# Pacing the first head's loads and moving the expert's first residues in a gated cross-attention and expert kernel

**Profiler page.** One profiled execution on the slowest core, in us unless ns is written; L12 is line 12 of the kernel. 1 busy time (PEld: TensorE's weight loads), 2 busy tenths in 40 slices (PEclk: granted clock), 3 DMA queues, 4 the chain that ended last, 5 costly groups with the idle time before them and its releaser, 6 DMA issues.

```text
span 2073.1 us, 37051 instructions
## 1 busy us (share of the span) xinstructions
PE 2043.7 (99%) x14148; PEld 1636.1 (79%) x14148; DVE 1484.7 (72%) x2315; ACT 1174.2 (57%) x2085; POOL 921.7 (44%) x894
## 2 busy tenths in 40 slices
PE   9998999999999999999999999899999999999999
PEld 8886877777777777777777777788888888888887
DVE  6443459999999999999999994455555646555554
ACT  3222258999999999999999993322222222222222
POOL 1111227787878787878787885550100101001010
PEclk9999999999999999999999999999999999999999
DMA  8567368556565665565556635962543434435241
GB/s 302 205 241 254 139 209 218 162 128 169 145 173 150 177 183 152 131 165 157 168 152 181 176 94 178 351 227 94 161 140 121 153 101 158 132 122 168 92 137 57
DMA packets 161185, 343.27 MB, mean 166 GB/s; under 512 B 17138, under 2 KB 49906, under 8 KB 158962
## 3 DMA queue, kind: packets, MB, share of 16 engines
q1 hardware_dynamic: 125698, 273.79, 44.8%
q10 hardware_dynamic: 35312, 67.11, 8.8%
HBM read 265.34 MB, written 75.50 MB: 164 GB/s over the span
## 4 chain that ended last, share of the span: by engine, by line
PE 94%; DVE 2%; DMA 1%; ACT 1%; POOL 1%; issue 1%; SPq 0%; ACTq 0%; DVEq 0%; POOLq 0%
PE bank L1167 22%; PE bank L1296 17%; PE bank L1311 16%; PE bank L1079 12%; PE bank L1182 11%; PE bank L1064 11%; PE bank L1241 4%; DMA q_scr<-qk_out 1%; PE bank L1259 1%; PE bank L1121 1%; DMA xin<-x 0%; DVE xs L851 0%; ACT xs L575 0%; DVE stats L813 0%; POOL y_hl L494 0%
## 5 line engine op out<-in xcount | busy, mean ns | idle before, releaser
L851 DVE CUSTOM_DVE_ANT_0 xs<-bank,bias_sb 128x1024 f32<-128x1024 f32 x512 | 609.8, 1220 | 30.8 <-PE bank L1079 30.4
L575 ACT ACTIVATE xs<-xs,exp_bias 128x1024 f32<-128x1024 f32 x512 | 582.4, 1144 | 13.4 <-DVE exp_bias L851 13.3
L480 POOL TENSOR_SCALAR xs<-xs,inv_sum 128x1024 f32<-128x1024 f32 x512 | 570.4, 1128 | 25.2
L1167 PEld LDWEIGHTS bank<-ident,xs 128*128 128x128 f32 x4096 | 467.6, 140 | 104.6 <-issue 44.6
L1167 PE MATMUL bank<-ident,xs 128*128 128x128 f32 x4096 | 536.2, 274 | 6.5 <-DVE qk_out L833 2.4
L764 ACT ACTIVATE h_full<-bank,b_sb 128x512 f32<-128x512 f32 x128 | 88.1, 688 | 516.4 <-PE bank L1296 516.4
L912 DVE COPY probsT<-bank 128x512 f32<-128x512 f32 x512 | 334.5, 685 | 21.5 <-PE bank L1167 21.5
L1079 PE MATMUL bank<-pack 128*128 128x512 f32 x1024 | 347.3, 430 | 0.0
L539 ACT ACTIVATE probsT<-bank 128x512 f32<-128x512 f32 x512 | 290.2, 595 | 74.5 <-PE bank L1167 65.7
L1296 PE MATMUL bank<-zT_u,w_hi 128*128 128x512 f32 x1024 | 315.8, 390 | 0.9 <-DVE w_lo L960 0.9
L1033 DVE TENSOR_TENSOR h_lo<-h_full,h_hi 128x512 fp32r<-128x512 f32 x128 | 96.7, 755 | 294.3 <-ACT h_hi L767 294.3
(11 more groups left out here) (104 smaller groups left out, 2200.3 us busy)
## 6 DMA issues: line engine op xcount, KB each, us to landing
bias_sb<-bias SPq DMA_DIRECT2D x128, 512.0 KB, 5.9
pack<-q_scr SPq DMA_DIRECT2D x128, 256.0 KB, 5.9
pack<-k_scr SPq DMA_DIRECT2D x128, 256.0 KB, 6.6
w_raw<-W1c SPq DMA_DIRECT2D x128, 256.0 KB, 2.7
w_raw<-W SPq DMA_DIRECT2D x128, 256.0 KB, 2.9
k_scr<-qk_out ACTq DMA_DIRECT2D x32, 512.0 KB, 3.7
q_scr<-qk_out ACTq DMA_DIRECT2D x32, 512.0 KB, 7.5
xin<-x SPq DMA_DIRECT2D x8, 1024.0 KB, 7.0
```

The source lines that it names most:

```text
L480: pool.tensor_scalar(xs[:, k, :], xs[:, k, :], inv_sum[:, k:k + 1], 0.0, ALU.mult, ALU.add).then_inc(normalised, 1)
L575: act.activation(xs[:, i, :], xs[:, i, :], ACT.Exp, bias=exp_bias[:, i:i + 1], scale=-1.0, accum_out=row_sum[:, i:i + 1]).then_inc(exp_rea ...
L851: dve.tensor_tensor_reduce(out=xs[:, j % NX, :], in0=scores_bank(j), in1=bias_sb[:, qt, :], scale=-INV_SCALE, scalar=3.4e38, op0=ALU.add, ...
L1167: last = pe.transpose(bank[:, pT_bank(h3, j, half), k * P:(k + 1) * P], xs[:, j % NX, kt * P:(kt + 1) * P], ident[:, :])
```

**Old kernel.**

| what | before |
|---|---|
| median of 3 runs | 2074.14 us (2073.39 to 2075.1) |
| profiled execution | 2074.9 us, span 2073.1 us |
| busy share of the span | TensorE 99%, VectorE 72%, ScalarE 57%, GpSimd 44% |
| TensorE's longest waits | 8.2 us for a residue of z (t = 6, near 200 us); 4.4 us for z of the projection; 2.4 us for the last residue of Q, before the first transposes of a tile |
| granted clock, 200 to 204 us and 204 to 208 us | 0.59 and 0.56 |
| granted clock, 1330 to 1340, 1340 to 1350 and 1350 to 1360 us | 0.87, 0.84 and 0.78 |
| DMA share, 184 to 208 us and 1310 to 1350 us | 1.02 to 1.04 and 1.01 to 1.09 |
| GpSimd's residue of y, one half batch | 4.59 us |

**Task.**

```python
# x: (4, 1024, 512); 16 heads of 32; each batch goes to one of 8 experts (512 -> 2048 -> 512)
q = layernorm(x) @ W_q;  k, v = split(ctx_1024 @ W_kv)
attn = softmax((q @ k.T + position_bias) / SCALE)      # per batch and head, 1024 x 1024
x = x + tanh(g_xattn) * ((attn @ v) @ W_proj)
z = layernorm(x)
e = argmax(mean(z, over tokens) @ Wr + br)             # one expert per batch
x = x + tanh(g_ffn) * (relu(z @ W1[e] + b1[e]) @ W2[e] + b2[e])
```

**Modification.** The loads of the first head wait for a count of finished products: the two halves of the first pack behind the first and third product of V in t = 5, bias tiles 0 to 5 behind every third product after that. Bias tiles 6 and 7 are now issued ahead of the second batch's pack. The eight pieces of the expert's residues leave t = 5 and go to t = 6 and 7. The x loads of the projection's first two half batches come before one store of y. The first three half-tile transposes each wait for the residue that frees their own bank, no longer for the last one of all; the last one is waited for at the first product with V, whose bank it frees.

```diff
-            def load_pack(h, b):
+            def load_pack(h, b, parts=(0, 1)):
                 wait_count(sp, scores_ready, TILES * (h - 1) + NQ * (b + 1))
-                for l in range(2):
+                for l in parts:
...
-                load_pack(0, 0)
+
+                due = OUTS * (NT - 3) + CT + 1
+                for l in range(2):
+                    sp.wait_ge(out_ready, due + 2 * l)
+                    load_pack(0, 0, (l,))
                 for qt in range(6):
+                    sp.wait_ge(out_ready, due + 4 + 3 * qt)
                     load_bias(0, qt)
                 sp.wait_ge(v_stored, 16)
                 load_v(0, 0)
+                sp.wait_ge(zT_ready, CT * NT)
+                load_bias(0, 6)
+                load_bias(0, 7)
                 for i in range(4):
                     sp.wait_ge(qk_stored[i], 16 * 2 * HB * 2)
                 load_pack(0, 1)
                 sp.wait_ge(v_stored, 32)
                 load_v(0, 1)
-                sp.wait_ge(zT_ready, CT * NT)
-                load_bias(0, 6)
-                load_bias(0, 7)
...
-            store_output(H - 1, 1)
             load_x(0, 0, 0)
             load_x(1, 0, 1)
+            store_output(H - 1, 1)
...
-                    piece = 3 * (t - (NT - 3)) + j
-                    if j < TT - 1 and 0 <= piece < CT + 4:
-                        first_piece(piece)
+                    for i in {(NT - 2, 0): (0, 1), (NT - 2, 1): (2, 3), (NT - 2, 2): (4,),
+                              (NT - 1, 0): (5,), (NT - 1, 1): (6,), (NT - 1, 2): (7,)}.get((t, j), ()):
+                        first_piece(i)
...
-                if isinstance(h, int) and TILES * h + j == 0 and half == 0:
-
-                    pe.wait_ge(dve_out, 2 * CT * NT)
+                if TILES * h + 2 * j + half < 3:
+
+                    pe.wait_ge(dve_out, 2 * CT * NT - 3 + 2 * j + half)
...
+                        if group == 0:
+
+                            pe.wait_ge(dve_out, 2 * CT * NT)
```

**Forecast.** TensorE is busy 99% of the span, so only its holes matter. Gains of 10.4 + 3.5 + 1.5 = 15.4 us gave 2058.7 us, range 2051 to 2065.

**Outcome.** Change in run time: -0.57%.

| what | after |
|---|---|
| median | 2062.05 us (2061.8 to 2062.69), before 2074.38 us beside it |
| ratio to the kernel before | 0.9943, 95% interval 0.993 to 0.9955 |
| profiled execution | 2061.8 us, span 2060.0 us |
| busy share of the span | TensorE 99%, VectorE 72%, ScalarE 57%, GpSimd 45% |

The kernel became 12.3 us faster. The 8.2 us wait near 200 us, which lies in half batch 5 and not 6, and the 4.4 us wait for z of the projection are gone from TensorE's waits; others came in their place. These are TensorE's three largest after: line, what it waited for, total us, times, longest us.

A forecast was written before the change was run, and what follows sets the result against it.

The forecast's parts named there:

- three terms: Gains counted: 10.4 us in the Q, K and V stage, 3.5 us in the projection, 1.5 us at the first tile's transposes.
- the term that failed: First tile's transposes: no longer waiting for the last subtraction (2.4 us); VectorE nearly full there, so 1.5 us counted.
- the second hole: Projection: VectorE stands 12.75 us before the first residue piece; 11.3 us lost, 3.5 us counted as gain, between 2 and 9.
- The reason given, that pacing spreads the bytes over some 55 us: Q, K and V stage: loads paced one per product or three spread over some 55 us, returning the whole 10.4 us.
- The forecast's way to a slower kernel: Paced loads meet V's 2 MB store and next Q stores; hole grows to some 13 us, y slips past 1350: about 2079 us.
- the 11.3 lost there: Projection: the last block, begun at 1356.01, could begin at about 1344.7 by the spacing of undisturbed blocks.
- The step that y's landing would take over: Projection: y of the last half batch landed only at 1343.36; ScalarE's 1.91 us and GpSimd's 4.59 us follow it.
- the forecast's 1350 us: Projection: earliest start allowed for the last block, about 1350, with a 5 us hole there costing some low clock.
- The x loads ahead of a store of y: Projection: the earlier x loads end no wait of the chain, so 0 was counted.

**Why the prediction was right, and where it was not.**

The forecast was 2058.7 us, within 2051 to 2065; measured were 2062.05 us. Two of its three terms held, one failed, and one reason behind a right number was wrong. The gain fell 3.1 us short of the 15.4 forecast, mainly by 1.5 us for the term that failed, 0.9 us lost on the way through the heads, and 0.6 us in the second hole.

**The main cause: the first head's loads are no longer issued together with the stores of Q (forecast 10.4 us, measured 10.46 us in the trace).** Before, SyncE issued them from 180 us on, when ScalarE was issuing four stores of Q. A store took 18.71 us, ScalarE's fourth copy of K started at 201.76 us instead of 192.45, and TensorE, whose banks for z ScalarE empties only after that copy, stood 8.2 us and then ran a few us at about half the clock (granted 0.56 from 204 to 208 us). With the old order and burst of these loads alone put back, the kernel took 2073.29 us, 11.2 us more than after the change.

**The reason given, that pacing spreads the bytes over some 55 us, was not what did it.** With the first pack and six bias tiles (4 MB) in one burst behind the first product of V, the kernel took 2062.81 us; with the same 4 MB in one burst at the old place it took 2073.64 us. The moment decides: the late burst starts at 196 us, when the stores of Q have landed and those of the next half batch are still to come; the early one starts at 180 us, together with four stores whose slots ScalarE needs next. The x and context loads (2 MB), in flight at 180 us in every run, were not varied. The single waits behind that first one make 0.8 us in the medians, which is within the intervals. The forecast's way to a slower kernel, the loads meeting the 2 MB store of V, cost nothing: that store took 9.5 us after the change and 12.1 us beside the late burst, and in neither did TensorE's chain wait for it. Page "DMA: Bandwidth & Descriptors" of the Trainium skill, section "Issuing engines are not separate DMA queues", says that transfers started by different engines run on the same 16 DMA engines and interleave. By that rule loads of SyncE delay stores of ScalarE, and the traces agree: a store of Q took 15.3 us in the median with the burst issued beside it and 9.4 us without.

**The second hole (forecast 3.5 us of the 11.3 lost there, measured 2.9 us).** The step that y's landing would take over held: VectorE's wait of 12.75 us before the first piece vanished, and the last block then waited for y of its half batch, which ScalarE copied at 1334.43 us and GpSimd finished at 1340.93 us. Before the change that block began at 1356.01 us; the forecast's 1350 us, less the 9.6 us by which everything ahead had moved up, is 1340.4 us, and 1340.98 us was measured. That half us is most of the miss. TensorE stood 5.4 us in front of the block (2.6 for ScalarE's copies of z, which come behind that of y, and 2.8 for the residue of y), where 5 were forecast. The low clock cost what the forecast left for it: 2.6 us (a block of 10.79 us instead of 8.20), against the 2.5 us between the 6 us that the block was to begin earlier and the 3.5 us counted. With the pieces alone put back the kernel took 2063.9 us, 1.9 us more. Without the load of that y, and ScalarE reading older data instead, it took 2054.55 us: 7.5 of the 8.4 us that the second hole still costs by the forecast's measure (11.3 less 2.9) hang on that transfer.

**The step that failed: "The transposes of the first tile no longer wait for the last subtraction (2.4 us) ... I count 1.5 us".** It was worth nothing. The transposes started earlier, ran out of banks earlier, and then waited 3.5 us in one piece for ScalarE's first copy, up to 293.29 us; the granted clock was 0.84 from 292 to 296 us and 0.74 from 296 to 300 us. With the old wait put back the kernel took 2062.13 us, 0.1 us from the changed kernel; the interval alone, over 5 us wide, would not exclude 1.5 us, but in the traces the projection starts at 1241.67 us with the old wait and at 1241.65 us without it. ScalarE's copy comes behind its exponentials and the additions of bias on VectorE, and this chain sets the time at the seam. TensorE's wait stood at its end. The forecast saw that VectorE was nearly full there, but took only 0.9 us off for it.

**Heads.** Of the 10.46 us won, 9.94 us were left at the first products with V, near 311 us, and 9.57 us when the projection started; the forecast took the gain to pass the heads whole. The first half us went with the seam's low clock. The rest went slowly over 900 us: with the old wait put back there was no low clock and no loss at 311 us, but the projection started at the same time. Why the heads return this difference was not found.

**The x loads ahead of a store of y (forecast 0).** The stretch at the start of the projection, from its first products (1251.22 us before, 1241.65 us after) to its second block (1267.48 and 1257.92 us), is 16.26 us before and 16.27 us after. This fits 0; no run put this part of the change back alone.

**What to carry to other kernels.**

In this kernel a burst of 4 MB of loads cost nothing clear of noise by its size alone. Look at which stores are in flight when it starts, and how much slack the engine that waits for their landing has, and issue it behind an event at which those stores are done. When a wait is taken from a chain, ask what the engine will wait for next: where the buffer it needs is freed by a longer chain, the wait only moves, and one long wait in place of short ones can cost clock on top (0.74 here, against 1.00 with the short ones). And behind the last wait that is removed stands the next transfer: its landing time, read from the trace before, gave the second gain to within 0.6 us.

**What the runs showed of the hardware that was not expected.**

A tiny operation of VectorE can be held for microseconds by GpSimd. The addition to 128x4 variances took 0.17 us at 1324.10 us in the changed kernel; the next one, while GpSimd made its residue of y, ended with it. The timeline of both:

```profile
1336.42 4.50 POOL L499 TENSOR_TENSOR y_hl<-y,y_hl 128x2048 fp32r<-128x2048 f32 x1 [6.33 <-ACT y_hl L544]
...
1336.76 4.20 DVE L1025 TENSOR_SCALAR var_eps<-moments 128x4 f32<-128x4 f32 x1
```

Page "SBUF — State Buffer" of the Trainium skill, section "Who interferes with whom", says that VectorE and GpSimd share one pair of ports, that VectorE's `tensor_scalar`, the operation seen here, can take this pair, and that whichever of the two comes second is then blocked for the whole instruction of the other. The trace agrees: the 4.20 us end at 1340.96 us, GpSimd's instruction at 1340.92 us. It cost nothing here: the next step with these variances is GpSimd's own, at 1341.03 us, and TensorE began the transposes that need them at 1351.97 us without a wait.
